# Splitting the second expert product of the last three batches into three fp32r products

## The chip, the cores and the metric

The kernel runs on one core of a Trainium2 chip. The metric is the device time of one execution in microseconds; lower is better.

## The reference

The input x has the shape (8, 512, 128). Each row is normalised, and the result xn feeds two branches. One is a gated Toeplitz branch (u and v by SiLU of a projection, a filter from a small network, a convolution along the sequence, an output projection). The other is a mixture of experts, of which this is the core:

```python
rw = jax.nn.softmax(x.mean(axis=1) @ Wr + br, axis=-1)      # one choice for each batch
tk_w, tk_i = jax.lax.top_k(rw_tok, TOP_K)                   # TOP_K = 2
tk_w = jax.nn.softmax(tk_w, axis=-1)
h = jax.nn.gelu(jnp.einsum('nd,edf->enf', x_flat, W1) + b1[:, None, :], approximate=False)
expert_out = jnp.einsum('enf,efd->end', h, W2) + b2[:, None, :]
out = jnp.einsum('ne,end->nd', cw, expert_out).reshape(b, s, d)
y = out + x                       # then a layer norm with gamma and beta
```

The output is x + s * silu(norm(y)), with s the other branch.

## The kernel before

The kernel is written for raw engines with semaphores. Each engine executes its own list in order, and an instruction that waits holds all that stand behind it on that engine. After a first phase (normalising, transposing, projecting, routing) comes a main loop over 64 steps. Step n belongs to batch b = n // 8, to one of two chosen experts, and to one of four blocks of 128 hidden units.

In step n TensorE executes `hidden(n + 2)` (the first product, three fp32r matmuls by the helper `three`, lines 935 to 937), then `expert_out(n)` (the second product, one fp32 matmul at line 1086, that shows as two records), and then what tables of numbers put at that step: `transpose_y` (line 1129, tables YT_AT), `transform_back` (line 1117, BACK_AT) and `mixed` (line 1141, S_AT). `three` splits each operand into a high part rounded to fp32r and the remainder, and adds hi·hi, hi·lo and lo·hi.

ScalarE computes `gelu(n)` from the PSUM bank that `hidden(n)` filled into a ring of four buffers (line 498), and between these the copies `w1_upper`, `experts_out` (yT, line 506), `odd_part` (line 514) and `gate_tanh` (line 521). There are two PSUM banks for the hidden products, so `hidden(n + 2)` waits for `gelu(n)`.

VectorE executes DVE_JOBS in the order of the numbers in that table, which are steps of the main loop. For a batch b these are: `w2` (line 703, multiplies the second weights by the expert's share), `sum` (`normalize_again` at line 692, the addition at line 887, and row statistics), `norm` (line 899, needs a root from GpSimd), `conv` (lines 876, 877 and 880, needs the inverse transform by TensorE and the copy by ScalarE), and `result` (lines 916, 919 and 922, needs the tanh by ScalarE). GpSimd executes POOL_JOBS: `w1_lower` (line 609), `gate_root` (lines 562 and 563) and `gate_affine` (lines 617 and 619). In the text below `sum(4)` is the job of batch 4.

Of the kernel before, what the change touches and what calls it, by code (L numbers as in the profile page):

```python
# [38 lines left out]
ALU = mybir.AluOpType  # L39
ACT = mybir.ActivationFunctionType  # L40
# [6 lines left out]
B, S, D = 8, 512, 128  # L47
E, F, TOPK = 8, 512, 2
# [30 lines left out]
TANH_AT = [21, 24, 31, 38, 46, 54, 64]  # L79


def in_order(at):

    return [job for _, job in sorted((tile, (kind, first + n)) for (kind, first), tiles in at.items()
                                     for n, tile in enumerate(tiles))]
# [8 lines left out]
    ("sum", 0): [15.5, 19.5, 26.3, 33.5, 42.1, 50.1, 58.1, 64.5],  # L94
    ("norm", 0): [16.7, 20.9, 27.8, 35, 43.3, 51.3, 59.3, 66],
    ("affine", B - 1): [67],
    ("result", 0): [26.7, 29.5, 32.4, 39.7, 48.5, 56, 63.5, 70]})
POOL_JOBS = in_order({
    ("w1", 1): [2.5, 10, 18, 26, 33, 41, 49],
    ("cs", 0): [5], ("layer", L): [3],  # L100
# [43 lines left out]
def build(nc, x, uv_w, o_w, pos_w, ln_w, ln_b, fc_w, out_ln_w, out_ln_b, out_w,  # L144
          W1, b1, W2, b2, Wr, br, gamma, beta, t_fwd, t_inv, t_lag, t_c128, t_c32, out):
    with ExitStack() as ctx:
# [3 lines left out]
        def sem(name):  # L150
            return ctx.enter_context(nc.semaphore(name))
# [10 lines left out]
        pm_hi = sb("pm_hi", [P, 2, NC, GB, D], F32R)  # L162
        pm_lo = sb("pm_lo", [P, 2, NC, GB, D], F32R)
# [3 lines left out]
        cs_hi = sb("cs_hi", [P, NC, 2, S], F32R)  # L167
        cs_lo = sb("cs_lo", [P, NC, 2, S], F32R)
# [87 lines left out]
        H_PS = bank[0:2]  # L256
        OUT_PS, EO_PS = bank[2:4]
# [39 lines left out]
            sem("idx_done"), sem("pick_done"), sem("pickT_ps"), sem("pickT_done"), sem("sel_ps"),  # L297
            sem("sel_done"))
        w1_hi_done, w1_split, w2_scaled = sem("w1_hi_done"), sem("w1_split"), sem("w2_scaled")
        h_ps, h_done, w2_mm = sem("h_ps"), sem("h_done"), sem("w2_mm")  # L300
        yT_done, y_ps, y_read = sem("yT_done"), sem("y_ps"), sem("y_read")
        rstd_done = sem("rstd_done")
        xn2_done, z_done, zg_done, th_done = sem("xn2_done"), sem("z_done"), sem("zg_done"), sem("th_done")
# [85 lines left out]
        def _(act_e):  # L389
# [262 lines left out]
        def _(dve):  # L652
# [44 lines left out]
            def w2_scale(b):  # L697

                dve.wait_ge(w2_in[b % 2], 16 * TOPK * (b // 2 + 1))
                if b == 0:  # L700
                    dve.wait_ge(sel_done, 1)
                for j in range(TOPK):
                    last = nc.vector.tensor_scalar(w2_s[:, b % 2, j], w2_s[:, b % 2, j],  # L703
                                                   cw_all[:, j, b:b + 1], None, ALU.mult)
                last.then_inc(w2_scaled, 1)

            def xn_lo(b):

# [203 lines left out]
            def result(b):  # L912
# [20 lines left out]
        def _(pe):  # L933
            def three(out_ps, w_hi, w_lo, m_hi, m_lo, start=True, stop=True):
                nc.tensor.matmul(out_ps, w_hi, m_hi, start=start, stop=False)  # L935
                nc.tensor.matmul(out_ps, w_hi, m_lo, start=False, stop=False)  # L936
                return nc.tensor.matmul(out_ps, w_lo, m_hi, start=False, stop=stop)  # L937
# [107 lines left out]
            for b in range(STEPS):  # L1045
                if b == LAYER_AT[0]:
# [3 lines left out]
                                     stop=True).then_inc(rpe_pe, 1)  # L1050
# [15 lines left out]
            def hidden(n):  # L1066

                b, j, c = n // HT, n % HT // FC, n % FC
                if n % FC == 0:
                    pe.wait_ge(w1_split, n // FC + 1)  # L1070
                if n >= 2:
                    pe.wait_ge(h_done, n - 1)
                col = slice(c * P, (c + 1) * P)
                three(H_PS[n % 2][:], w1_hi[:, b % 2, j, col], w1_lo[:, b % 2, j, col],
                      xT_hi[:, b], xT_lo[:, b]).then_inc(h_ps, 1)

            def expert_out(n):
# [119 lines left out]
```

## Time and profile before

| | us |
|---|---|
| median of 3 runs | 260.67 |
| lowest, highest | 260.37, 262.89 |
| the profiled execution | 262.89 |
| its span in the trace | 261.1 |

The span runs from the first to the last instruction of the trace; the profiled execution took 1.8 us more than its span, and it is the slowest of the three runs shown. On the page TensorE is busy for 86% of the span, VectorE for 62%, GpSimd for 41% and ScalarE for 38%.

### The profile page before, as it was taken

What the parts mean: (1) busy time and instruction counts of PE and PEld (TensorE: products, weight loads), DVE (VectorE), ACT (ScalarE), POOL (GpSimd) and SP (SyncE); (2) the same over time, 40 slices, a digit from 0 to 9 for tenths busy, and PEclk for the clock granted to TensorE, in tenths of its full rate; (3) what the DMA queues carried; (4) which work ended last, traced back from release to release, by engine and by line L of the source; (5) the groups of instructions that cost most, each with busy time, mean ns of one, the idle gap of its engine ahead of it and who ended that gap; (6) DMA issues with size and microseconds to landing.
All of it is one profiled execution on the core that took longest, in us unless ns stands there. A gap on an engine that the chain in (4) does not pass through costs nothing.

```text
span 261.1 us, 3020 instructions
## 1 busy us (share of the span) xinstructions
PE 223.6 (86%) x912; PEld 162.6 (62%) x912; DVE 163.2 (62%) x412; ACT 99.7 (38%) x172; POOL 106.4 (41%) x105
## 2 busy tenths in 40 slices
PE   0567979999949999999768999999869999999960
PEld 0346859896625687777444778777636686756650
DVE  2999973315170200799998488649999735452494
ACT  2226835626935624332205122342145325263400
POOL 1556642060591300349687224038583603501310
PEclk9999965555986999999979999999999999999995
DMA  8318400335173220020201400420503604010011
GB/s 209 99 44 320 206 0 0 113 96 145 42 212 153 80 83 0 9 71 0 50 30 48 115 18 25 121 82 0 122 0 96 189 0 121 0 40 3 1 40 40
DMA packets 25016, 19.72 MB, mean 76 GB/s; under 512 B 1368, under 2 KB 22528, under 8 KB 24616
## 3 DMA queue, kind: packets, MB, share of 16 engines
q1 hardware_dynamic: 24624, 19.23, 24.6%
q10 hardware_dynamic: 376, 0.30, 0.5%
q8 instruction: 7, 0.11, 0.2%
q14 instruction: 9, 0.07, 0.1%
HBM read 17.43 MB, written 2.10 MB: 75 GB/s over the span
## 4 chain that ended last, share of the span: by engine, by line
PE 51%; DVE 33%; POOL 6%; issue 5%; DMA 1%; ACT 1%; POOLq 0%; DVEq 0%; ACTq 0%
PE bank L1086 13%; PE bank L1117 8%; PE bank L935 7%; PE bank L937 7%; PE bank L936 7%; DVE yb L692 5%; DVE xn L683 3%; DVE zb L899 3%; PE bank L1014 3%; DVE stats L664 2%; DVE prod L735 2%; PE bank L1141 2%; DVE ystats L664 2%; POOL zb L617 2%; DVE prod L869 1%
## 5 line engine op out<-in xcount | busy, mean ns | idle before, releaser
L498 ACT ACTIVATE h_ring<-bank,b_sel 128x512 f32<-128x512 f32 x64 | 43.8, 686 | 64.0 <-PE bank L937 63.8
L1086 PE MATMUL bank<-h_ring,w_s 128*128 128x512 f32 x128 | 67.1, 609 | 0.5
L935 PE MATMUL bank<-xT_hi,w_hi 128*128 128x512 f32 x64 | 41.5, 648 | 2.3 <-ACT h_ring L498 2.0
L609 POOL TENSOR_TENSOR w_lo<-w_raw,w_hi 128x512 fp32r<-128x512 f32 x16 | 20.8, 1323 | 42.1 <-ACT w_hi L452 42.1
L1117 PE MATMUL bank<-inv_sb,Y 128*128 128x256 f32 x128 | 31.0, 396 | 5.4 <-POOL Y L602 4.4
L1117 PEld LDWEIGHTS bank<-inv_sb,Y 128*128 128x128 f32 x128 | 25.2, 199 | 12.8 <-POOL Y L602 5.2
L1086 PEld LDWEIGHTS bank<-h_ring,w_s 128*128 128x128 f32 x128 | 24.6, 195 | 8.5 <-issue 3.1
L936 PE MATMUL bank<-xT_lo,w_hi 128*128 128x512 f32 x64 | 26.4, 413 | 0.0
L937 PE MATMUL bank<-xT_hi,w_lo 128*128 128x512 f32 x64 | 26.4, 412 | 0.0
L601 POOL TENSOR_TENSOR Y<-prod 128x512 f32<-128x512 f32 x8 | 11.1, 1384 | 33.2 <-DVE prod L869 33.2
L935 PEld LDWEIGHTS bank<-xT_hi,w_hi 128*128 128x128 f32 x64 | 12.9, 201 | 12.3 <-issue 7.9
L703 DVE TENSOR_SCALAR w_s<-w_s,cw_all 128x512 f32<-128x512 f32 x16 | 12.4, 813 | 11.7 <-DMA w_s<-in_L_ffn_W 11.7
L692 DVE TENSOR_SCALAR yb<-x_ring,mv,rstd 128x128 f32<-128x128 f32 x32 | 18.9, 652 | 0.0
L947 PE MATMUL bank<-c,xn 128*128 128x128 f32 x32 | 7.5, 378 | 12.7 <-DVE xn L683 12.7
L865 DVE TENSOR_TENSOR prod<-bank,A_sb 128x512 f32<-128x512 f32 x8 | 5.4, 674 | 20.1 <-PE bank L937 20.1
L936 PEld LDWEIGHTS bank<-xT_lo,w_hi 128*128 128x128 f32 x64 | 12.9, 201 | 7.8 <-issue 7.2
L562 POOL TENSOR_SCALAR root<-ymv 128x4 f32<-128x4 f32 x8 | 2.2, 271 | 36.7 <-DVE ymv L667 36.7
L514 ACT ACTIVATE O_sb<-bank 128x256 f32<-128x256 f32 x8 | 3.1, 384 | 35.7 <-PE bank L1117 35.7
L899 DVE TENSOR_SCALAR zb<-yb,ymv,yrstd 128x128 f32<-128x128 f32 x32 | 13.8, 491 | 4.5 <-POOL yrstd L563 4.4
L935 PE MATMUL bank<-pm_hi,cs_hi 128*128 128x512 f32 x32 | 15.4, 482 | 0.7 <-DVE prod L866 0.7
L937 PEld LDWEIGHTS bank<-xT_hi,w_lo 128*128 128x128 f32 x64 | 12.7, 199 | 3.0
L947 PEld LDWEIGHTS bank<-c,xn 128*128 128x128 f32 x32 | 5.0, 194 | 14.4 <-DVE xn L683 14.3
(150 smaller groups left out, 447.9 us busy)
## 6 DMA issues: line engine op xcount, KB each, us to landing
x_ring<-in_L_attn_x SPq DMA_DIRECT2D x16, 256.0 KB, 3.3
w_raw<-in_L_ffn_W SPq DMA_DIRECT2D x16, 256.0 KB, 2.7
w_s<-in_L_ffn_W SPq DMA_DIRECT2D x16, 256.0 KB, 2.9
Y<-table_lag SPq DMA_DIRECT2D x1, 2048.0 KB, 9.2
out_dram<-x_ring SPq DMA_DIRECT2D x8, 256.0 KB, 2.3
inv_sb<-table_fwd SPq DMA_DIRECT2D x1, 1024.0 KB, 4.8
inv_sb<-table_inv SPq DMA_DIRECT2D x1, 1024.0 KB, 4.9
c<-table_c ACTq DMA_DIRECT2D x1, 202.0 KB, 2.8
```

What stands on the lines that cost most here:

```text
L498: nc.scalar.activation(h_ring[:, n % NH], H_PS[n % 2][:], ACT.Gelu, bias=b1_sel[:, c, j, b:b + 1]).then_inc(h_done, 1)
L601: nc.gpsimd.tensor_tensor(Y[:, q % KC, 0], prod[:, 0], prod[:, 2], ALU.subtract)
L609: nc.gpsimd.tensor_tensor(w1_lo[:, b % 2, j], w1_raw[:, j], w1_hi[:, b % 2, j], ALU.subtract).then_inc(w1_split, 1)
L692: last = nc.vector.tensor_scalar(yb[:, b % 2, t], x_ring[:, b % NX, t], mv[:, b, t, 0:1], rstd[:, b, t:t + 1], ALU.subtract, ALU.mult)
L703: last = nc.vector.tensor_scalar(w2_s[:, b % 2, j], w2_s[:, b % 2, j], cw_all[:, j, b:b + 1], None, ALU.mult)
L899: last = nc.vector.tensor_scalar(zb[:, b % 2, t], yb[:, b % 2, t], ymv[:, t, 0:1], yrstd[:, t:t + 1], ALU.subtract, ALU.mult)
L935: nc.tensor.matmul(out_ps, w_hi, m_hi, start=start, stop=False)
L936: nc.tensor.matmul(out_ps, w_hi, m_lo, start=False, stop=False)
L937: return nc.tensor.matmul(out_ps, w_lo, m_hi, start=False, stop=stop)
L947: last = nc.tensor.transpose(T_PS[b % NR][:, t * P:(t + 1) * P], xn[:, b % 2, t], ident)
L1086: nc.tensor.matmul(OUT_PS[:], w2_s[:, b % 2, j, c], h_ring[:, n % NH], start=(i == 0), stop=(i == HT - 1)).then_inc(w2_mm, 1)
L1117: last = nc.tensor.matmul(EO_PS[:, ri * S // 2:(ri + 1) * S // 2], Y[:, kc, ri, b % GB], inv_sb[:, kc, ri], start=(kc == 0), stop=(kc == K ...
```

## The change

For batches 5, 6 and 7 (steps 40 to 63) the second product is split like the first.

```diff
+SPLIT_FROM = 5
...
-    ("result", 0): [26.7, 29.5, 32.4, 39.7, 48.5, 56, 63.5, 70]})
+    ("result", 0): [26.7, 29.5, 32.4, 39.7, 48.5, 56, 63.5, 70],
+    ("h", HT * SPLIT_FROM): [n - 0.8 for n in range(HT * SPLIT_FROM, HT * B)]})
...
                 nc.scalar.activation(h_ring[:, n % NH], H_PS[n % 2][:], ACT.Gelu,
                                      bias=b1_sel[:, c, j, b:b + 1]).then_inc(h_done, 1)
+                if b >= SPLIT_FROM:
+
+                    if n == HT * SPLIT_FROM:
+                        act_e.wait_ge(vim_ps, KC * B // GB)
+                    nc.scalar.activation(h_hi[:, n % NH], H_PS[n % 2][:], ACT.Gelu,
+                                         bias=b1_sel[:, c, j, b:b + 1]).then_inc(h_hi_done, 1)
...
+                    if b == SPLIT_FROM:
+                        dve.wait_ge(vim_ps, KC * B // GB)
+                    for j in range(TOPK):
+                        last = nc.vector.tensor_scalar(w2_hi[:, b % 2, j], w2_s[:, b % 2, j],
+                                                       cw_all[:, j, b:b + 1], None, ALU.mult)
+                    step(last)
+                    for j in range(TOPK):
+                        last = nc.vector.scalar_tensor_tensor(
+                            out=w2_lo[:, b % 2, j], in0=w2_s[:, b % 2, j], scalar=cw_all[:, j, b:b + 1],
+                            in1=w2_hi[:, b % 2, j], op0=ALU.mult, op1=ALU.subtract)
                 last.then_inc(w2_scaled, 1)
+
+            def h_lower(n):
+
+                dve.wait_ge(h_hi_done, n - HT * SPLIT_FROM + 1)
+                if n == HT * SPLIT_FROM:
+                    dve.wait_ge(vim_ps, KC * B // GB)
+                nc.vector.tensor_tensor(h_lo[:, n % NH], h_ring[:, n % NH], h_hi[:, n % NH],
+                                        ALU.subtract).then_inc(h_split, 1)
...
+                if n - 2 >= HT * SPLIT_FROM:
+                    pe.wait_ge(h_hi_done, n - 1 - HT * SPLIT_FROM)
...
+                else:
+                    pe.wait_ge(h_split, n - HT * SPLIT_FROM + 1)
+                    three(OUT_PS[:], w2_hi[:, b % 2, j, c], w2_lo[:, b % 2, j, c],
+                          h_hi[:, n % NH], h_lo[:, n % NH],
+                          start=(i == 0), stop=(i == HT - 1)).then_inc(w2_mm, 1)
```

The high and low parts stand in memory that the forward transform no longer needs (`h_hi` and `h_lo` in pm_hi and pm_lo, `w2_hi` and `w2_lo` in cs_hi and cs_lo).

On VectorE, from the last products of the spectrum (prod) to the statistics of batch 4, this stands before:

```order
L869 TENSOR_TENSOR prod<-bank,A_sb 128x512
L703 TENSOR_SCALAR w_s<-w_s,cw_all 128x512 x2
L916 SCALAR_TENSOR_TENSOR th<-th,zb 128x512
L919 TENSOR_TENSOR th<-bank,th 128x512
L922 SCALAR_TENSOR_TENSOR x_ring<-th,x_ring 128x512
L692 TENSOR_SCALAR yb<-x_ring,mv,rstd 128x128 x4
L887 TENSOR_TENSOR yb<-bank,yb 128x512
```

and this with the change (L740 is `h_lower`, here for steps 40, then 41 and 42):

```order
L905 TENSOR_TENSOR prod<-bank,A_sb 128x512
L726 TENSOR_SCALAR cs_hi<-w_s,cw_all 128x512 x2
L730 SCALAR_TENSOR_TENSOR cs_lo<-w_s,cw_all,cs_hi 128x512 x2
L740 TENSOR_TENSOR pm_lo<-h_ring,pm_hi 128x512
L952 SCALAR_TENSOR_TENSOR th<-th,zb 128x512
L955 TENSOR_TENSOR th<-bank,th 128x512
L958 SCALAR_TENSOR_TENSOR x_ring<-th,x_ring 128x512
L740 TENSOR_TENSOR pm_lo<-h_ring,pm_hi 128x512 x2
L707 TENSOR_SCALAR yb<-x_ring,mv,rstd 128x128 x4
L923 TENSOR_TENSOR yb<-bank,yb 128x512
```

`w2(5)` grew from two instructions to four, and the subtraction of step 40 stands ahead of `result(3)`, those of steps 41 and 42 behind it. The next piece of VectorE's list with the change goes from `sum(4)` to the split of the weights of batch 6:

```order
L707 TENSOR_SCALAR yb<-x_ring,mv,rstd 128x128 x4
L923 TENSOR_TENSOR yb<-bank,yb 128x512
L679 BN_STATS ystats<-yb 128x6 x4
L682 BN_AGGR ymv<-ystats 128x2 x4
L740 TENSOR_TENSOR pm_lo<-h_ring,pm_hi 128x512 x2
L935 TENSOR_SCALAR zb<-yb,ymv,yrstd 128x128 x4
L912 TENSOR_TENSOR conv<-bank,O_sb 128x256
L913 TENSOR_TENSOR conv<-bank,O_sb 128x256
L916 TENSOR_TENSOR uT<-uT,conv 128x512
L740 TENSOR_TENSOR pm_lo<-h_ring,pm_hi 128x512
L726 TENSOR_SCALAR cs_hi<-w_s,cw_all 128x512 x2
```

The subtractions of steps 43 and 44 stand behind `sum(4)`, and that of step 45 behind `norm(4)` and `conv(4)`. Batches 5 and 6 have the same pattern.

On TensorE the steps 43 and 44 stand like this with the change (bank2 takes the second product; before there was one row L1086 in place of each three on bank2):

```order
L971 MATMUL bank1<-xT_hi,w1_hi 128x512
L972 MATMUL bank1<-xT_lo,w1_hi 128x512
L973 MATMUL bank1<-xT_hi,w1_lo 128x512
L971 MATMUL bank2<-pm_hi,cs_hi 128x512
L972 MATMUL bank2<-pm_lo,cs_hi 128x512
L973 MATMUL bank2<-pm_hi,cs_lo 128x512
L971 MATMUL bank0<-xT_hi,w1_hi 128x512
L972 MATMUL bank0<-xT_lo,w1_hi 128x512
L973 MATMUL bank0<-xT_hi,w1_lo 128x512
```

No instruction of TensorE changed its place among the others; only the second product has three instructions now.

## Rows read from the trace of the kernel before

**Rows 1.** The chain that ended last: start us, us, what.

```profile
198.20 0.86 PE bank L1086 x2
201.05 3.45 PE bank L1117 x16
246.14 0.70 DVE th L916
```

**Rows 2.** Busy time by stretch, steps 39 to 57 of the main loop.

```profile
core 0: us, PE busy (x) PEld busy (x) DVE busy (x) ACT busy (x) POOL busy (x), PEclk, DMA share, GB/s
191.70:238.40 46.70, 44.29 (x174) 30.24 (x174) 28.39 (x64) 21.17 (x34) 16.65 (x15) 1.00 0.22 63
```

**Rows 3.** Timeline of TensorE: second products of steps 41, 45, 54; a first product.

```profile
197.57 0.40 PE L936 MATMUL bank<-xT_lo,w_hi 128*128 128x512 f32 x1
197.80 0.40 PE L937 MATMUL bank<-xT_hi,w_lo 128*128 128x512 f32 x1
198.04 1.02 PE L1086 MATMUL bank<-h_ring,w_s 128*128 128x512 f32 x2
...
208.15 1.02 PE L1086 MATMUL bank<-h_ring,w_s 128*128 128x512 f32 x2
...
231.64 1.02 PE L1086 MATMUL bank<-h_ring,w_s 128*128 128x512 f32 x2
```

**Rows 4.** Timeline of VectorE from `w2(5)` to `conv(4)`.

```profile
192.07 2.08 DVE L703 TENSOR_SCALAR w_s<-w_s,cw_all 128x512 f32<-128x512 f32 x2
194.08 1.76 DVE L916 SCALAR_TENSOR_TENSOR th<-th,zb 128x512 f32<-128x512 f32 x1
...
197.21 3.06 DVE L692 TENSOR_SCALAR yb<-x_ring,mv,rstd 128x128 f32<-128x128 f32 x4
...
202.00 0.38 DVE L667 BATCH_NORM_AGGREGATE ymv<-ystats 128x2 f32<-128x6 f32 x4
203.85 1.11 DVE L899 TENSOR_SCALAR zb<-yb,ymv,yrstd 128x128 f32<-128x128 f32 x4 [1.47 <-POOL yrstd L563]
...
205.74 1.13 DVE L880 TENSOR_TENSOR uT<-uT,conv 128x512 f32<-128x512 f32 x1
```

**Rows 5.** Timeline of GpSimd from 189.

```profile
189.84 1.29 POOL L617 TENSOR_TENSOR zb<-zb,gam 128x512 f32<-128x512 f32 x1 [0.42 <-DVE zb L899]
...
193.83 1.46 POOL L602 TENSOR_TENSOR Y<-prod 128x512 f32<-128x512 f32 x1
...
197.59 2.59 POOL L609 TENSOR_TENSOR w_lo<-w_raw,w_hi 128x512 fp32r<-128x512 f32 x2 [2.30 <-ACT w_hi L452]
```

**Rows 6.** Timeline of VectorE where GpSimd is idle.

```profile
214.47 0.69 DVE L916 SCALAR_TENSOR_TENSOR th<-th,zb 128x512 f32<-128x512 f32 x1
215.19 0.69 DVE L919 TENSOR_TENSOR th<-bank,th 128x512 f32<-128x512 f32 x1
...
216.53 1.11 DVE L692 TENSOR_SCALAR yb<-x_ring,mv,rstd 128x128 f32<-128x128 f32 x4
...
228.35 0.87 DVE L703 TENSOR_SCALAR w_s<-w_s,cw_all 128x512 f32<-128x512 f32 x2
```

**Rows 7.** Timeline of VectorE: an earlier split beside GpSimd and alone; a product.

```profile
134.30 1.64 DVE L723 TENSOR_TENSOR pm_lo<-pm,pm_hi 128x512 fp32r<-128x512 f32 x1
...
141.57 0.69 DVE L723 TENSOR_TENSOR pm_lo<-pm,pm_hi 128x512 fp32r<-128x512 f32 x1
...
189.68 0.68 DVE L865 TENSOR_TENSOR prod<-bank,A_sb 128x512 f32<-128x512 f32 x1
```

**Rows 8.** Timeline of ScalarE around step 40.

```profile
193.03 1.25 ACT L498 ACTIVATE h_ring<-bank,b_sel 128x512 f32<-128x512 f32 x2
```

**Rows 9.** Stretches of one microsecond around two stalls of TensorE; columns as in rows 2.

```profile
74.00:75.00 1.00, 0.00 (x0) 0.00 (x0) 1.00 (x1) 0.57 (x1) 1.00 (x1) 1.00 0.70 201
...
81.00:82.00 1.00, 1.00 (x4) 0.81 (x3) 0.00 (x0) 0.06 (x1) 0.00 (x0) 0.50 0.01 0
...
192.00:193.00 1.00, 0.00 (x0) 0.00 (x0) 1.00 (x3) 0.50 (x1) 1.00 (x2) 1.00 0.00 0
```

More of the change, by code:

```diff
@@ L244, in build @@
         fmean, lmean, l0c = y1[:, 384:384 + L], y1[0:RG, 400:402], y1[0:RG, 416:416 + R]
+        h_hi, h_lo = (t[:].rearrange("p a c b d -> p (a c b d)").rearrange("p (n s) -> p n s", n=NH)
+                      for t in (pm_hi, pm_lo))
+        w2_hi, w2_lo = (t[:].rearrange("p c r k -> p (c r k)")
+                        .rearrange("p (a j c d) -> p a j c d", a=2, j=TOPK, c=FC) for t in (cs_hi, cs_lo))
         ident, same, sign = c128[:, 0:P], c128[:, P:2 * P], c128[:, 2 * P:2 * P + 4]
@@ L299, in build @@
         w1_hi_done, w1_split, w2_scaled = sem("w1_hi_done"), sem("w1_split"), sem("w2_scaled")
-        h_ps, h_done, w2_mm = sem("h_ps"), sem("h_done"), sem("w2_mm")
+        h_ps, h_done, h_hi_done, h_split, w2_mm = (
+            sem("h_ps"), sem("h_done"), sem("h_hi_done"), sem("h_split"), sem("w2_mm"))
         yT_done, y_ps, y_read = sem("yT_done"), sem("y_ps"), sem("y_read")
@@ L701, in w2_scale @@
                     dve.wait_ge(sel_done, 1)
-                for j in range(TOPK):
-                    last = nc.vector.tensor_scalar(w2_s[:, b % 2, j], w2_s[:, b % 2, j],
-                                                   cw_all[:, j, b:b + 1], None, ALU.mult)
-                last.then_inc(w2_scaled, 1)
+                if b < SPLIT_FROM:
+                    for j in range(TOPK):
+                        last = nc.vector.tensor_scalar(w2_s[:, b % 2, j], w2_s[:, b % 2, j],
+                                                       cw_all[:, j, b:b + 1], None, ALU.mult)
[4 more added lines that the diff above has]
+                        last = nc.vector.tensor_scalar(w2_hi[:, b % 2, j], w2_s[:, b % 2, j],
+                                                       cw_all[:, j, b:b + 1], None, ALU.mult)
+                    step(last)
+                    for j in range(TOPK):
+                        last = nc.vector.scalar_tensor_tensor(
+                            out=w2_lo[:, b % 2, j], in0=w2_s[:, b % 2, j], scalar=cw_all[:, j, b:b + 1],
+                            in1=w2_hi[:, b % 2, j], op0=ALU.mult, op1=ALU.subtract)
+                last.then_inc(w2_scaled, 1)
+            def h_lower(n):
[4 more added lines that the diff above has]
+                                        ALU.subtract).then_inc(h_split, 1)
             def xn_lo(b):
@@ L926, in _ @@
             jobs = {"w2": w2_scale, "eps": layer_eps, "spread": layer_spread, "layer": layer_norm,
-                    "products": products, "conv": convolved, "split": split_fold,
+                    "h": h_lower, "products": products, "conv": convolved, "split": split_fold,
                     "sum": gate_sum, "norm": gate_norm, "affine": gate_affine, "result": result}
@@ L1085, in expert_out @@
                 j, c = i // FC, i % FC
-                nc.tensor.matmul(OUT_PS[:], w2_s[:, b % 2, j, c], h_ring[:, n % NH],
-                                 start=(i == 0), stop=(i == HT - 1)).then_inc(w2_mm, 1)
+                if b < SPLIT_FROM:
+                    nc.tensor.matmul(OUT_PS[:], w2_s[:, b % 2, j, c], h_ring[:, n % NH],
+                                     start=(i == 0), stop=(i == HT - 1)).then_inc(w2_mm, 1)
+                else:
+                    pe.wait_ge(h_split, n - HT * SPLIT_FROM + 1)
+                    three(OUT_PS[:], w2_hi[:, b % 2, j, c], w2_lo[:, b % 2, j, c],
+                          h_hi[:, n % NH], h_lo[:, n % NH],
+                          start=(i == 0), stop=(i == HT - 1)).then_inc(w2_mm, 1)
             def transform(q):
```

## The prediction

> **What bounds the kernel now.** I read the chain of waits first. In the stretch that the change touches it goes through TensorE nearly without a break, one second product of 0.86 us after the other; it enters from ScalarE at 193 [rows 8] and leaves for VectorE at 246.14, where `result(6)` begins [rows 1]. So TensorE's time per step is the bound for steps 40 to 63. The table by stretch shows how near the others are: in 46.7 us TensorE is busy for 44.3, VectorE for 28.4, ScalarE for 21.2 and GpSimd for 16.7, at full clock [rows 2]. VectorE has 18.3 us free there. Behind 246.14 about 15 us of a serial tail follow, in which TensorE has little part.
>
> **What TensorE saves.** In the timeline the fp32r matmuls of a first product start 0.23 us apart (197.57, 197.80), though each record lasts 0.40, and the fp32 product that follows starts 0.24 us behind the last one [rows 3]; on the chain that product costs 0.86 us [rows 1]. Three fp32r matmuls are then 3 x 0.23 = 0.69 us. The saving is 0.17 us for each of 24 steps, 4.1 us, if nothing else is late.
>
> **What ScalarE gets.** A second gelu for each of 24 steps. Two behind each other took 1.25 us [rows 8], so one more costs about 0.6, and 0.6 x 24 = 14.4 us. ScalarE then has some 2 x 0.6 = 1.2 to 1.3 us of gelu in a step of at least 0.69 + 0.69 = 1.38 us. Where TensorE has nothing but steps, ScalarE is almost full, but each batch also has an inverse transform of 3.45 us on TensorE [rows 1], in which it catches up. The PSUM bank is freed 0.6 us later; TensorE has a second product, a first product and another second product (2.1 us) between filling it and needing it again. I take zero for that, and half a microsecond where the copy of yT falls between (step 48).
>
> **What VectorE gets.** First `h_lower`, 24 subtractions with both inputs in SBUF. The nearest row is the split of pm, same form and shape: 0.69 us alone and 1.64 beside GpSimd [rows 7]. I take 0.7, and 0.8 to 0.9 where GpSimd is busy. Second, `w2` in batches 5 to 7: the two multiplications stay (0.87 us alone, 2.08 beside GpSimd [rows 4, 6]), and two three-operand instructions come on top. Such a one took 0.69 alone and 1.76 beside GpSimd [rows 4, 6], so +1.4 us for a pair, up to 2.5 or more. Together 24 x 0.7 + 3 x 1.4 = 21 us of new work against 18.3 us of free time. But the sum matters less than the order: TensorE now waits in every step for VectorE, and VectorE executes in order. Whatever stands between two subtractions is a delay of TensorE, beyond a lead of one or two steps. I therefore follow VectorE's list from 192.07, when it is free for `w2(5)` in both kernels, and compare the start of the second product of a step with that of before.
>
> *Steps 40 and 41.* The multiplications of `w2(5)` end at 192.07 + 2.08 = 194.15, as before. The first three-operand instruction stands where `result(3)` stood, beside GpSimd's L602 that lasts until 195.29 [rows 5], and I give it the same 1.7: 195.8. The second 0.7: 196.5. `h_lower(40)` 0.7: 197.2. `result(3)`, three instructions 0.72 apart and alone [rows 6], 2.1: 199.3. `h_lower(41)` 0.7: 200.0. So step 41's second product starts at 200.1 and not at 198.04 [rows 3]: **+2.1**. Were GpSimd no hindrance, it would be +1.0.
>
> *Steps 42 to 45.* `h_lower(42)`: 200.7. `sum(4)` took from 197.21 to 202.38, 5.2 us, beside GpSimd's w1 subtractions; alone its first part takes 1.1 and not 3.06 [rows 4, 6], so 3.2 in all. These subtractions now start later, with ScalarE's copies, and meet part of it: I take 4.4, to 205.1. `h_lower` of 43 and 44, 1.3: 206.4; in that time GpSimd delivers the root, for which VectorE waited 1.47 before [rows 4]. `norm(4)` 1.1: 207.5. `conv(4)` 1.9 as before [rows 4]: 209.4. `h_lower(45)` 0.9: 210.3. Step 45 starts at 210.4 and not at 208.15 [rows 3]: **+2.25**. The inverse transform of step 42 lies beside this and covers steps 43 and 44.
>
> *Steps 46 to 54.* Behind step 45 stand an inverse transform and `mixed` (3.3 + 0.8), and VectorE gets ahead. TensorE leads until step 50, and gains 0.17 a step less the half microsecond at step 48: step 50 is 1.6 late. The same pattern comes again: `sum(5)` from 222.3, 4.4; two subtractions 1.2; a wait of 0.3 for the root and `norm(5)` 1.1; `conv(6)` 1.8; `h_lower(53)` 0.8: 231.9. `w2(7)` 2.1 (0.87 + 0.7 + 0.6) and `h_lower(54)` 0.6: 234.6. Step 54 starts at 234.7 and not at 231.64 [rows 3]: **+3.1**.
>
> *Steps 55 to 63 and the tail.* There is no inverse transform until the end, so a step would be 1.38 us; but `result(5)` (2.1), `sum(6)` (3.2, alone) and `norm(6)` (1.1) now stand between the subtractions, eight steps of 0.65 between them: 11.6 us on VectorE, against 8 x 1.38 + 0.4 + 0.8 = 12.2 on TensorE. Neither gains on the time before. The last subtraction ends at about 249.0, and `result(6)`, which stands behind it, begins at 249.3 and not at 246.14 [rows 1]: **+3.2**. From there the tail of 15 us is as it was.
>
> The sum: 261.1 + 3.2 = 264.3 us of span, 266.1 for an execution like the profiled one. That one is 2.2 above the median of the three runs; against the median it is 260.67 + 3.2 = 263.9 us.
>
> **The rivals.** *A, covered.* VectorE's additions fit into its free time, the lead of a step or two is enough, and TensorE keeps its 4.1 us: 256.6. For it: VectorE waits long in steps 46, 50 and 57, and 21 us is my own estimate, of which 2 or 3 go if GpSimd is rarely in the way. Against it: between two subtractions stand up to 4 us of other work (norm, conv) and 3 to 5 (sum), and the first 8 us of the stretch have no free time at all on VectorE [rows 4]. Chance 0.12.
>
> *B, half covered.* The same as my forecast with the lower price at each place (+1.0 at step 41, `sum` at 3.2 in all three batches), so that TensorE's saving balances: -2.5 to +1.5, 258.2 to 262.2. Chance 0.16.
>
> *C, GpSimd in the way.* One subtraction takes 0.69 alone and 1.64 beside GpSimd [rows 7], which is busy for 36% of the stretch [rows 2]. 24 x 0.36 x 0.95 = 8.2 us more; I have put in about 2 of these already, and perhaps two thirds of the rest are on the path: +4, so 268. It decides from the point where a subtraction meets GpSimd in more than a few steps. Chance 0.14. The Trainium skill, in SBUF — State Buffer, section "SBUF: two separate sides", says that VectorE and GpSimd share one port pair, that a VectorE instruction with two SBUF inputs needs it against a GpSimd instruction that reads SBUF, and that the later one "fully blocks". By that rule the two rows are a wait of the one for the other's end, each of the subtractions is exposed to it, and the addition would be the one of this rival; by the trace, a product with one input in PSUM stayed at 0.68 us while L617 began beside it [rows 5, 7], which agrees.
>
> *D, the clock.* TensorE was idle for 3.5 us around 75, and the granted clock then was 0.50 (1.2 GHz), still so from 81 to 82 with TensorE busy; the stall around 192, of 2 us, left it at 1.00 (2.4 GHz) [rows 9]. A step at the low clock costs about 1.4 us more, and such a stretch has two: +3, so 267. The stalls I expect are 1 to 1.4 us each, but the first three lie close behind one another at 192 to 200. Chance 0.08.
>
> *E, no faster product.* If the three matmuls don't follow at 0.23, TensorE saves nothing. As VectorE leads at most places, this costs only about 1 us more: it lies within the forecast's range.
>
> **How the numbers follow.** The forecast with its own range of +1.5 to +5.3 (262.2 to 266.0), bounds from GpSimd being rarely or often in the way, has 0.50. About 1% (2.6 us) is what a measurement of this kernel can tell from no change, so the borders are 258.1 and 263.3. Faster: A, and a little of B, 0.13. Within: most of B, and the lower quarter of the forecast, 0.29. Slower: the rest of the forecast, C and D, 0.58. The range for 8 in 10 leaves out A and the far end of C and D together: 258.5 to 269.
>
> **What would show it.** TensorE: the second product as three records 0.23 us apart; waits for VectorE's subtraction in front of it at steps 41, 45, 53 and 54, 1 to 1.5 us each, and none at steps 46 to 50. VectorE busy for about 50 of the 50 us from 192, its waits gone there. ScalarE in no wait list of TensorE beyond a microsecond or so. `result(6)` begins 3 us later; the tail behind it keeps its 15 us. The forecast is wrong if VectorE shows idle time in that stretch of 10 us or more, if its subtractions last over 1 us on average, or if the clock row shows a stretch at the lower level between 192 and 245.

## The result and the profile after

The changed kernel takes 270.14 us (median of 4 runs, 268.58 to 271.22) and the kernel before 260.52 us (4 runs). The ratio is 1.0335, with a 95% interval of 1.0251 to 1.0419: 3.4% slower, 9.6 us by these medians, where 3.2 us were forecast. (The ratio also counts two later runs of the changed kernel, of 267.75 and 269.04 us, and leaves out a slow one of 279.86, so it stands a little below the quotient of the medians.) It is slower through the wait that was forecast; the size is three times as large, and outside the range of 258.5 to 269.

The span of the profiled execution is 269.5 us. The first phase and the first steps took 2.9 us less in this execution than in that of before, before any changed instruction runs: `w2(5)` begins at 189.16 and not at 192.07 [rows 4]. Times of steps are therefore counted from the start of `w2(5)`. So counted, to the end of VectorE's last instruction, the kernel before takes 66.2 us and the changed one 77.5: 11.3 us more.

The busy times of the changed kernel, from its page, in the first row; the other two are its costliest groups of the new work (columns: busy us and mean ns of one, then idle time in front and what ended it):

```profile
PE 222.8 (83%) x936; PEld 167.1 (62%) x936; DVE 186.3 (69%) x442; ACT 112.6 (42%) x196; POOL 111.1 (41%) x105
...
L971 PE MATMUL bank<-pm_hi,cs_hi 128*128 128x512 f32 x56 | 26.8, 478 | 9.1 <-DVE pm_lo L740 7.3
...
L740 DVE TENSOR_TENSOR pm_lo<-h_ring,pm_hi 128x512 fp32r<-128x512 f32 x24 | 21.6, 922 | 4.4 <-ACT pm_hi L513 4.3
```

VectorE is busy for 23 us more. The 24 subtractions take 21.6 us: 0.92 us each on average, and not 0.7. TensorE now waits for them.

The timeline of TensorE shows where (in brackets the idle time in front and what ended it); these rows answer to [rows 3], second products of steps 41, 45, 50, 53, 54 and 55:

```profile
198.07 0.47 PE L971 MATMUL bank<-pm_hi,cs_hi 128*128 128x512 f32 x1 [1.48 <-DVE pm_lo L740]
...
209.72 0.47 PE L971 MATMUL bank<-pm_hi,cs_hi 128*128 128x512 f32 x1 [2.00 <-DVE pm_lo L740]
210.03 0.40 PE L972 MATMUL bank<-pm_lo,cs_hi 128*128 128x512 f32 x1
210.26 0.40 PE L973 MATMUL bank<-pm_hi,cs_lo 128*128 128x512 f32 x1
...
223.24 0.40 PE L971 MATMUL bank<-pm_hi,cs_hi 128*128 128x512 f32 x1
...
233.91 0.77 PE L971 MATMUL bank<-pm_hi,cs_hi 128*128 128x512 f32 x1 [2.91 <-DVE pm_lo L740]
...
236.75 0.76 PE L971 MATMUL bank<-pm_hi,cs_hi 128*128 128x512 f32 x1
...
239.45 0.63 PE L971 MATMUL bank<-pm_hi,cs_hi 128*128 128x512 f32 x1
```

In the kernel before, the second products of steps 50 and 53 and VectorE's last instruction stand here:

```profile
221.97 1.02 PE L1086 MATMUL bank<-h_ring,w_s 128*128 128x512 f32 x2
230.09 1.02 PE L1086 MATMUL bank<-h_ring,w_s 128*128 128x512 f32 x2
257.61 0.69 DVE L922 SCALAR_TENSOR_TENSOR x_ring<-th,x_ring 128x512 f32<-128x512 f32 x1
```

At full clock three fp32r matmuls follow one another at 0.23 to 0.31 us, as assumed. The waits at steps 41, 45 and 53 are where the prediction had them; the one that it had at step 54 does not show. The wait of step 41 is within its 1 to 1.5 us, those of steps 45 and 53 are longer. The timeline of VectorE tells why:

```profile
189.16 2.08 DVE L726 TENSOR_SCALAR cs_hi<-w_s,cw_all 128x512 fp32r<-128x512 f32 x2
191.28 2.31 DVE L730 SCALAR_TENSOR_TENSOR cs_lo<-w_s,cw_all,cs_hi 128x512 fp32r<-128x512 f32 x2
193.51 0.68 DVE L740 TENSOR_TENSOR pm_lo<-h_ring,pm_hi 128x512 fp32r<-128x512 f32 x1
...
196.16 3.45 DVE L740 TENSOR_TENSOR pm_lo<-h_ring,pm_hi 128x512 fp32r<-128x512 f32 x2
...
204.87 1.11 DVE L935 TENSOR_SCALAR zb<-yb,ymv,yrstd 128x128 f32<-128x128 f32 x4 [0.93 <-POOL yrstd L578]
...
207.83 1.75 DVE L740 TENSOR_TENSOR pm_lo<-h_ring,pm_hi 128x512 fp32r<-128x512 f32 x1
...
221.08 1.77 DVE L740 TENSOR_TENSOR pm_lo<-h_ring,pm_hi 128x512 fp32r<-128x512 f32 x1
...
232.02 1.75 DVE L740 TENSOR_TENSOR pm_lo<-h_ring,pm_hi 128x512 fp32r<-128x512 f32 x1
...
254.53 0.69 DVE L952 SCALAR_TENSOR_TENSOR th<-th,zb 128x512 f32<-128x512 f32 x1 [1.83 <-ACT th L536]
...
266.00 0.69 DVE L958 SCALAR_TENSOR_TENSOR x_ring<-th,x_ring 128x512 f32<-128x512 f32 x1
```

A subtraction takes 0.68 us alone (193.51) and 1.75 where it meets GpSimd: those of steps 41 and 42 (3.45 for the pair), 45, 50 and 53; that of step 63 takes 1.07. GpSimd's timeline shows the other half of the meetings:

```profile
196.11 2.96 POOL L624 TENSOR_TENSOR w_lo<-w_raw,w_hi 128x512 fp32r<-128x512 f32 x2 [3.73 <-ACT w_hi L461]
...
207.44 1.59 POOL L634 TENSOR_TENSOR zb<-zb,bet 128x512 f32<-128x512 f32 x1
...
231.63 1.59 POOL L634 TENSOR_TENSOR zb<-zb,bet 128x512 f32<-128x512 f32 x1
...
249.87 2.28 POOL L632 TENSOR_TENSOR zb<-zb,gam 128x512 f32<-128x512 f32 x1 [1.23 <-DVE zb L935]
252.22 1.61 POOL L634 TENSOR_TENSOR zb<-zb,bet 128x512 f32<-128x512 f32 x1
```

The subtraction of step 45 ends at 209.58 and that of step 53 at 233.77, each 0.55 us behind the end of GpSimd's addition (209.03 and 233.22); the pair of steps 41 and 42 ends at 199.61, 0.54 us behind GpSimd's pair (199.07). So a long subtraction looks like a short one that starts late: its length goes by how long GpSimd's instruction still lasts.

The subtractions of steps 45 and 53 come right behind `norm` and `conv`, and that is when GpSimd does the affine that `norm` releases: the order of the list makes them meet in batches 4 and 5. At the end it is GpSimd that pays. Beside the subtractions of steps 61 and 62, which stay short (1.29 us for the pair at 249.70), the affine of batch 6 takes 3.9 us in place of 2.5 (1.27 + 1.26 in the trace of before) and holds the tanh and `result(6)`. The 1.59 us of the two additions L634 above are not a price of the subtractions: beside `conv`'s product the addition of batch 4 took 1.60 in the kernel before as well.

Last, the granted clock, in stretches of the changed kernel (columns as in rows 2). Behind the stall of 2.9 us ahead of step 53 it is at the lower level (0.50, 1.2 GHz) for 6 us:

```profile
230.00:234.00 4.00, 1.09 (x6) 0.61 (x4) 3.97 (x6) 1.69 (x4) 2.87 (x2) 0.91 0.00 0
234.00:240.00 6.00, 6.00 (x14) 4.30 (x15) 4.99 (x9) 2.62 (x5) 0.00 (x0) 0.50 0.01 1
```

### The profile page after: what moved, and what is told of

It reads as the page before. It is cut to its first block, busy times and chain, and to the rows that moved or that the text cites. A ratio compares the mean times of both kernels' runs of the same rounds, so it can differ in the third digit from the quotient of the medians.

```text
span 269.5 us, 3165 instructions
## 1 busy us (share of the span) xinstructions
PE 222.8 (83%) x936; PEld 167.1 (62%) x936; DVE 186.3 (69%) x442; ACT 112.6 (42%) x196; POOL 111.1 (41%) x105
## 4 chain that ended last, share of the span: by engine, by line
DVE 45%; PE 36%; POOL 7%; issue 6%; ACT 3%; DMA 1%; POOLq 0%; DVEq 0%; ACTq 0%
PE bank L971 6%; PE bank L1125 6%; DVE yb L707 6%; PE bank L973 6%; PE bank L972 6%; PE bank L1161 5%; DVE zb L935 4%; DVE pm_lo L740 4%; DVE xn L698 3%; PE bank L1050 3%; DVE ystats L679 2%; DVE stats L679 2%; DVE yb L923 2%; DVE prod L771 2%; DVE prod L901 2%
## 5 line engine op out<-in xcount | busy, mean ns | idle before, releaser
L1125 PE MATMUL bank<-h_ring,w_s 128*128 128x512 f32 x80 | 42.4, 612 | 0.1
L624 POOL TENSOR_TENSOR w_lo<-w_raw,w_hi 128x512 fp32r<-128x512 f32 x16 | 22.0, 1394 | 42.7 <-ACT w_hi L461 42.7
L971 PE MATMUL bank<-xT_hi,w_hi 128*128 128x512 f32 x64 | 36.7, 573 | 2.3 <-ACT h_ring L507 2.2
L971 PE MATMUL bank<-pm_hi,cs_hi 128*128 128x512 f32 x56 | 26.8, 478 | 9.1 <-DVE pm_lo L740 7.3
L740 DVE TENSOR_TENSOR pm_lo<-h_ring,pm_hi 128x512 fp32r<-128x512 f32 x24 | 21.6, 922 | 4.4 <-ACT pm_hi L513 4.3
L972 PE MATMUL bank<-pm_lo,cs_hi 128*128 128x512 f32 x56 | 22.7, 405 | 0.0
L973 PE MATMUL bank<-pm_hi,cs_lo 128*128 128x512 f32 x56 | 22.6, 403 | 0.0
L971 PEld LDWEIGHTS bank<-pm_hi,cs_hi 128*128 128x128 f32 x56 | 10.9, 195 | 17.7 <-issue 11.8
L577 POOL TENSOR_SCALAR root<-ymv 128x4 f32<-128x4 f32 x8 | 3.2, 402 | 40.7 <-DVE ymv L682 40.7
L1125 PEld LDWEIGHTS bank<-h_ring,w_s 128*128 128x128 f32 x80 | 15.7, 197 | 4.2 <-issue 0.5
```

Source lines behind the costliest of these rows:

```text
L624: nc.gpsimd.tensor_tensor(w1_lo[:, b % 2, j], w1_raw[:, j], w1_hi[:, b % 2, j], ALU.subtract).then_inc(w1_split, 1)
L740: nc.vector.tensor_tensor(h_lo[:, n % NH], h_ring[:, n % NH], h_hi[:, n % NH], ALU.subtract).then_inc(h_split, 1)
```

## The experiments

My theory after the result: the loss is the subtraction in VectorE's ordered list, waited for closely by TensorE, and two thirds of it come from the price of a subtraction beside GpSimd. The rivals: the order of the list alone; ScalarE's second gelu; the split of the weights; the clock. All ratios are to the kernel before on the same chip, 95% intervals in brackets. "From `w2(5)`" is the time from there to the end of VectorE's last instruction, in one trace: 66.2 us before, 77.5 with the change. These single values carry perhaps 1 us (the kernel before has 66.2 in its trace and 67.3 with GpSimd quiet in experiment 3, at medians within 0.1%).

**1. Without the subtractions.**

```diff
-    ("h", HT * SPLIT_FROM): [n - 0.8 for n in range(HT * SPLIT_FROM, HT * B)]})
...
-                    pe.wait_ge(h_split, n - HT * SPLIT_FROM + 1)
+                    pe.wait_ge(h_hi_done, n - HT * SPLIT_FROM + 1)
...
-                          h_hi[:, n % NH], h_lo[:, n % NH],
+                          h_hi[:, n % NH], h_hi[:, n % NH],
```

Expected: 

> The change with its 24 subtractions on VectorE taken out: the third fp32r product of a second product reads the high part of h in place of the low part, and waits for ScalarE's second gelu instead of VectorE. It leaves out the low part of h; TensorE and ScalarE do the same work as with the change, and the four-instruction split of the weights stays. Theory (the loss is the subtractions standing in VectorE's ordered list): TensorE keeps most of its 4.1 us, less about 1 us at step 40, so about 3 us faster than the kernel before, ratio 0.985 to 0.995. Rival (ScalarE's second gelu or slow fp32r products hold TensorE): still slower than before, ratio 1.01 or more.

Measured: 258.33 us, ratio 0.993 (0.9883 to 0.9978); from `w2(5)` 65.3 us. The second gelu, the split of the weights and the fp32r products are all still there, and the kernel is 0.7% faster than before, inside the range of the theory. So none of these makes the loss; the subtractions and the wait for them do. Of TensorE's 4.1 us about half (0.7%, 1.8 us) arrive.

**2. The second gelu and the subtractions on the kernel before.** The fp32 product and the weights scaled in place come back:

```diff
-                        last = nc.vector.tensor_scalar(w2_hi[:, b % 2, j], w2_s[:, b % 2, j],
-                                                       cw_all[:, j, b:b + 1], None, ALU.mult)
...
+                    last = nc.vector.tensor_scalar(w2_s[:, b % 2, j], w2_s[:, b % 2, j],
+                                                   cw_all[:, j, b:b + 1], None, ALU.mult)
...
                     pe.wait_ge(h_split, n - HT * SPLIT_FROM + 1)
-                    three(OUT_PS[:], w2_hi[:, b % 2, j, c], w2_lo[:, b % 2, j, c],
-                          h_hi[:, n % NH], h_lo[:, n % NH],
-                          start=(i == 0), stop=(i == HT - 1)).then_inc(w2_mm, 1)
+                    nc.tensor.matmul(OUT_PS[:], w2_s[:, b % 2, j, c], h_ring[:, n % NH],
+                                     start=(i == 0), stop=(i == HT - 1)).then_inc(w2_mm, 1)
```

Expected: 

> The second gelu and the 24 subtractions with their waits, but the second product stays one fp32 matmul on h_ring and w2 is scaled in place as before. Theory (VectorE's list): the delays at steps 41, 45, 50 to 54 and 61 to 63 come all the same, without the 1.4 us or more of each weight split; slower than before by 7 to 10 us, ratio 1.025 to 1.04. Rival (the weight split or the fp32r products cost it): within 1% of before.

Measured: 269.12 us, ratio 1.0302 (1.0213 to 1.039); from `w2(5)` 75.3 us; a subtraction takes 899 ns on average. Nearly the whole loss is there with nothing of the new product, within the range of the theory. The rival that the split of the weights or the new product costs it falls.

**3. GpSimd quiet, with the change and without.** The same edit in both kernels:

```diff
-                    nc.gpsimd.tensor_tensor(w1_lo[:, b % 2, j], w1_raw[:, j], w1_hi[:, b % 2, j],
-                                            ALU.subtract).then_inc(w1_split, 1)
+                    k = F if b < 6 else 8
+                    nc.gpsimd.tensor_tensor(w1_lo[:, b % 2, j, 0:k], w1_raw[:, j, 0:k],
+                                            w1_hi[:, b % 2, j, 0:k], ALU.subtract).then_inc(w1_split, 1)
...
+                t, k = (NT, D) if b < 4 else (1, 8)
+                step(nc.gpsimd.tensor_tensor(zb[:, b % 2, 0:t, 0:k], zb[:, b % 2, 0:t, 0:k],
+                                             bcast(gam[:, 0:k].unsqueeze(1), [P, t, k]), ALU.mult))
```

(the addition of beta likewise.) This leaves out most of the gate affine of batches 4 to 6 and of the low part of w1 for batches 6 and 7, so only its time is of use. Expected with the change: 

> The change, with GpSimd quiet in the stretch: its gate affine of batches 4 to 6 and its subtraction of w1 for batches 6 and 7 work on 8 columns only. It leaves out most of that work. Theory C (one subtraction beside a GpSimd instruction takes 1.7 us and not 0.7, and slows GpSimd in turn): at least eight subtractions drop from 1.7 to 0.7 us; the changed kernel gains 6 to 9 us more than the kernel before does from the same edit. Rival (the order of the list alone): the gain is that of the kernel before to within 2 us.

Expected without: 

> The control: the kernel before with the same quiet GpSimd (most of the gate affine of batches 4 to 6 and of the w1 subtraction for batches 6 and 7 left out). TensorE is the bound there, so all theories expect little: 0 to 2 us faster, by the affine of batch 6 (2.5 us) that stands on the way to the tail.

Measured: 260.87 us with the change, ratio 1.0018 (0.9978 to 1.0059), and 260.56 us without, ratio 1.0007 (0.9959 to 1.0055). From `w2(5)`: 67.2 and 67.3 us. The changed kernel gains 9.3 us by the medians from an edit that gives the kernel before nothing. Its subtractions, in the row by shape, are all short now:

```profile
L742 DVE TENSOR_TENSOR pm_lo<-h_ring,pm_hi 128x512 fp32r<-128x512 f32 x24 | 15.8, 683 | 3.2 <-ACT pm_hi L513 3.1
```

The gain is at the upper end of what theory C said. Its count was not: it expected eight or more subtractions to drop from 1.7 us, and five did (those of steps 41, 42, 45, 50 and 53; that of step 63 dropped from 1.07). 24 x (0.922 - 0.683) is 5.7 us. The rest of the 9.3 may be the tanh that GpSimd delivered late, `sum(5)` and the products of `conv` beside it, and the clock; no run takes these apart.

**4. One operand in PSUM.** All work is done, GpSimd's too; only the place of the full-precision gelu changes:

```diff
+                if n >= HT * SPLIT_FROM + 2:
+                    act_e.wait_ge(h_split, n - 2 - HT * SPLIT_FROM + 1)
+                h_out = h_ring[:, n % NH] if b < SPLIT_FROM else V_RI[n % 2][:]
-                nc.scalar.activation(h_ring[:, n % NH], H_PS[n % 2][:], ACT.Gelu,
+                nc.scalar.activation(h_out, H_PS[n % 2][:], ACT.Gelu,
...
-                nc.vector.tensor_tensor(h_lo[:, n % NH], h_ring[:, n % NH], h_hi[:, n % NH],
+                nc.vector.tensor_tensor(h_lo[:, n % NH], V_RI[n % 2][:], h_hi[:, n % NH],
```

Expected: 

> The change with the full-precision gelu of batches 5 to 7 written to the two PSUM banks that the forward transform has left free, so that a subtraction has one input in PSUM and one in SBUF; the first gelu of a step then waits for the subtraction two steps before. All work is done, GpSimd's too. Theory C (two inputs in SBUF against GpSimd): the subtractions fall to 0.7 us on average, GpSimd's affine to 1.3 us, and the time comes to that of the quiet GpSimd, 259 to 262 us, ratio 0.995 to 1.005. Rival (any load of VectorE in its list costs this, or GpSimd work slows it whatever the operands): ratio 1.02 or more.

Measured: 263.29 us, ratio 1.0114 (1.0051 to 1.0178). That is outside both expectations, halfway from that of theory C to that of its rival. From `w2(5)` 69.9 us, 7.6 less than with the change, 3.7 more than before. What theory C said of the subtractions came: they take 0.68 us on average. The row by shape, and the two engines where `conv(4)` and `norm(4)` release GpSimd:

```profile
L745 DVE TENSOR_TENSOR pm_lo<-bank,pm_hi 128x512 fp32r<-128x512 f32 x24 | 15.8, 681 | 3.7 <-ACT pm_hi L518 3.6
```

```profile
205.19 1.22 DVE L921 TENSOR_TENSOR uT<-uT,conv 128x512 f32<-128x512 f32 x1
206.34 0.68 DVE L745 TENSOR_TENSOR pm_lo<-bank,pm_hi 128x512 fp32r<-128x512 f32 x1
```

```profile
205.95 1.60 POOL L639 TENSOR_TENSOR zb<-zb,bet 128x512 f32<-128x512 f32 x1
```

From 206.34 to 207.02 the subtraction executes inside GpSimd's addition and is as short as alone, while the product just in front of it, with both inputs in SBUF, took 1.22. With the change the subtraction at the same place took 1.75. So it isn't GpSimd's activity as such, but two inputs in SBUF beside it.

What keeps this version from the time of experiment 3 is, at least in part, other work of VectorE beside GpSimd. The first part of `sum(4)` and of `sum(5)` here, and then with GpSimd quiet:

```profile
197.18 2.62 DVE L712 TENSOR_SCALAR yb<-x_ring,mv,rstd 128x128 f32<-128x128 f32 x4
219.10 2.46 DVE L712 TENSOR_SCALAR yb<-x_ring,mv,rstd 128x128 f32<-128x128 f32 x4
```

```profile
195.29 1.11 DVE L709 TENSOR_SCALAR yb<-x_ring,mv,rstd 128x128 f32<-128x128 f32 x4
216.24 1.10 DVE L709 TENSOR_SCALAR yb<-x_ring,mv,rstd 128x128 f32<-128x128 f32 x4
```

These two places alone are 2.9 us; the two traces differ by 2.7 from `w2(5)`, with smaller terms going both ways.

**5. The order of the list.**

```diff
-    ("h", HT * SPLIT_FROM): [n - 0.8 for n in range(HT * SPLIT_FROM, HT * B)]})
+    ("h", HT * SPLIT_FROM): [n - 1.7 for n in range(HT * SPLIT_FROM, HT * B)]})
```

Expected: 

> The change with every subtraction 0.9 step earlier in VectorE's list (n - 1.7 in place of n - 0.8), nothing else: the subtraction of step 45 then stands ahead of norm(4) and conv(4), that of 41 and 42 ahead of or right behind result(3). If the order of the list is the main cost, TensorE's waits at steps 45 and 53 go and it gains 4 us or more against the change (ratio below 1.02). If the subtractions' length beside GpSimd is the main cost, it stays within 2 us of the change, and VectorE's waits for ScalarE grow.

Measured: 268.27 us, ratio 1.0312 (1.0249 to 1.0375); from `w2(5)` 76.5 us. The wait of VectorE for ScalarE's second gelu grows from 4.3 to 7.5 us, as the second theory said, and the median stays within 2 us of the change (268.27 and 270.14). TensorE's waits at steps 45 and 53 did go, as the first theory said, but one of 2.7 us stands at step 54 in their place: behind `conv` the subtractions of steps 46 and 54 now stand, and they take 1.75 and 1.74 us. The meeting went to the next step's subtraction. Moving the subtractions forward by a step doesn't mend it. This doesn't show that no order would.

**6. The wait loosened.** As experiment 2, but TensorE waits for the gelu alone, and ScalarE waits for the subtraction of four steps back:

```diff
-                    pe.wait_ge(h_split, n - HT * SPLIT_FROM + 1)
+                    pe.wait_ge(h_hi_done, n - HT * SPLIT_FROM + 1)
...
                     act_e.wait_ge(w2_mm, n - NH + 1)
+                if n >= HT * SPLIT_FROM + NH:
+                    act_e.wait_ge(h_split, n - NH - HT * SPLIT_FROM + 1)
```

Expected: 

> The second gelu and the 24 subtractions on top of the kernel before (fp32 second product, weights scaled in place), as in the run where that product waited for the subtraction, but with TensorE waiting for the gelu alone; ScalarE waits for the subtraction four steps back before it overwrites the ring. If TensorE's close wait for VectorE is what costs, most of the 3% of that run goes (ratio 1.005 to 1.015, the rest by VectorE being late with the tail). If the load on VectorE and GpSimd costs it wherever the wait stands, the ratio stays at 1.025 or more.

Measured: 263.72 us, ratio 1.012 (1.008 to 1.016); from `w2(5)` 70.7 us, 4.6 less than in experiment 2. The subtractions are as long as there (908 ns). So the same long subtractions cost 3.0% when the next product waits for each and 1.2% when it needn't. The loss needs two things together: a long subtraction, and a wait close behind it.

**7. The clock.** Unused matmuls fill TensorE's stalls:

```diff
+                    if n in (45, 53):
+                        pe.wait_ge(vim_read, KC * B // GB)
+                        for k in range(8 if n == 53 else 4):
+                            nc.tensor.matmul(V_RI[0][:], w2_hi[:, b % 2, j, c], xT_hi[:, b],
+                                             start=True, stop=True)
                     pe.wait_ge(h_split, n - HT * SPLIT_FROM + 1)
```

Expected: 

> The change with idle time of TensorE filled: 4 fp32r matmuls into a free PSUM bank ahead of the wait of step 45 and 8 ahead of that of step 53, whose results nobody reads. Theory D (clock): the granted clock no longer falls behind step 53, and the time falls by 1.5 to 3 us against the change. Rival (VectorE leads there at either clock): no difference beyond 1 us.

Measured: 268.66 us, ratio 1.0366 (1.0291 to 1.044), against 1.0335 of the change: no difference that shows. The clock did stay up:

```profile
230.00:236.00 6.00, 3.62 (x15) 2.41 (x14) 5.96 (x9) 3.06 (x5) 1.09 (x1) 1.00 0.00 1
```

and from `w2(5)` it took 76.0 us, 1.5 less than the change's 77.5. In the traces this difference lies behind step 53: the subtraction of step 53 ends 44.6 us behind the start of `w2(5)` with the change and 44.4 here, `result(6)` starts at 65.4 and 63.9. And with the change the second product of step 55 starts 2.70 us behind that of step 54, at the lower clock (236.75 and 239.45), where it is 1.45 here. So the two traces give the clock some 1.3 us of the 11.3; the medians are 1.5 us apart, the ratios don't show it, and neither expectation is decided. The clock isn't the main cause.

This trace differs from that of the change in one more thing. The subtractions of steps 41 and 42 didn't meet GpSimd here, but `sum(4)` behind them did:

```profile
194.26 1.29 DVE L740 TENSOR_TENSOR pm_lo<-h_ring,pm_hi 128x512 fp32r<-128x512 f32 x2
195.47 3.07 DVE L707 TENSOR_SCALAR yb<-x_ring,mv,rstd 128x128 f32<-128x128 f32 x4
```

With the change it was 3.45 for the pair and 1.10 for `sum(4)` (199.54). The sums are near each other, 4.4 and 4.6 us. So which instruction of VectorE meets GpSimd's subtraction of w1 isn't fixed by the program alone; in both traces one did, at nearly the same cost.

**8. The last batch alone.** `SPLIT_FROM = 7`, for the change and for the version of experiment 4.

```diff
-SPLIT_FROM = 5
+SPLIT_FROM = 7
```

Expected of the change: 

> The change with SPLIT_FROM = 7, for steps 56 to 63 alone. VectorE's list has result(5), sum(6), norm(6) and result(6) there, and GpSimd only its affine of batch 6, which meets the subtractions of steps 61 to 63. TensorE can save 8 x 0.17 = 1.4 us; by the trace of the change the three subtractions beside GpSimd and the later tanh cost 2 to 3 us. Expected ratio 1.00 to 1.01; if a third of the loss goes with each batch, 1.011.

Expected of the other: 

> The version with the full-precision gelu in PSUM, for steps 56 to 63 alone. Without the collision of operands TensorE's 1.4 us should show in part: ratio 0.995 to 1.002, and 0.5% or more below the run with the subtraction's two inputs in SBUF.

Measured: 262.84 us, ratio 1.0087 (1.0058 to 1.0117), and 260.92 us, ratio 1.002 (0.9987 to 1.0053). Both are within what was expected, though 1.0087 doesn't part the first expectation from its alternative of a third of the loss. The operand in PSUM is worth 0.7% here. Even then the 1.4 us that TensorE could save in eight steps don't arrive: the kernel is at best level with that before.

**9. Two products in place of three.**

```diff
-                    pe.wait_ge(h_split, n - HT * SPLIT_FROM + 1)
-                    three(OUT_PS[:], w2_hi[:, b % 2, j, c], w2_lo[:, b % 2, j, c],
-                          h_hi[:, n % NH], h_lo[:, n % NH],
-                          start=(i == 0), stop=(i == HT - 1)).then_inc(w2_mm, 1)
+                    nc.tensor.matmul(OUT_PS[:], w2_hi[:, b % 2, j, c], h_hi[:, n % NH],
+                                     start=(i == 0), stop=False)
+                    nc.tensor.matmul(OUT_PS[:], w2_lo[:, b % 2, j, c], h_hi[:, n % NH],
+                                     start=False, stop=(i == HT - 1)).then_inc(w2_mm, 1)
```

with one gelu for each step, written to `h_hi`. Expected: 

> The second product of batches 5 to 7 in two fp32r matmuls: it leaves out the low part of h wholly, with its subtraction, the second gelu and the third matmul; the weights stay split. TensorE saves 0.86 - 0.46 = 0.40 us in each of 24 steps, 9.6 us, ScalarE and VectorE do as before but for the split of the weights. Expected 8 us less than before at best, 4 to 8 us with the waits at step 40 and for the root and tanh: ratio 0.97 to 0.985. Rival (ScalarE's or VectorE's lists, not TensorE, hold the stretch once it is shorter): ratio 0.99 as without the subtractions.

Measured: 252.96 us, ratio 0.9703 (0.9632 to 0.9774); from `w2(5)` 60.4 us, 5.8 less than before. It is the fastest version run, 7 us faster than the kernel before by the medians, and pays with precision: h enters at fp32r. Of 9.6 us that TensorE could save, 5.8 arrive in the trace, within the expected 4 to 8. In its trace no subtraction is left, and TensorE has no wait of a microsecond or more between step 41 and the end of the steps.

## Why the prediction was wrong

The wait for VectorE's ordered list was forecast and came; its price was wrong. The step that failed is the term of the sum for `h_lower`: "I take 0.7, and 0.8 to 0.9 where GpSimd is busy". Beside GpSimd it is 1.75, near to the upper of the two rows that I had (1.64, [rows 7]), and the average is 0.92. A second term was put at nothing: what VectorE's new work does to GpSimd. Point by point, counted from `w2(5)`, the second product or instruction later than before:

| | forecast | measured |
|---|---|---|
| step 41 | 2.1 | 2.9 |
| step 45 | 2.25 | 4.5 |
| step 50 | 1.6 | 4.2 |
| step 53 | 1.9 | 6.7 |
| step 54 | 3.1 | 8.0 |
| `result(6)` | 3.2 | 11.3 |
| the end | 3.2 | 11.3 |

*TensorE's saving:* right. The three products follow at 0.23 us, and experiments 1 and 9 turn it into time once the subtraction is gone.

*ScalarE's second gelu:* right, it costs nothing that shows (experiment 1).

*The weights' split:* right at `w2(5)`. I put 2.4 for the three-operand pair, the trace has 2.31. In batch 6 the pair took 1.42 us.

*The subtraction beside GpSimd:* wrong, as said. At steps 41, 42, 45, 50 and 53 the error is 0.85 to 1.1 us each time, and at 41, 45 and 53 TensorE has no lead to swallow it. I had given these places 0.7 to 0.9, and in rival C treated a meeting as chance, 36% of the time. For steps 45 and 53 it isn't chance: `norm` releases GpSimd's affine, and their subtraction starts 3 us behind the start of `norm` in the list, so they meet in both batches.

*Up to step 45* two more terms were off. `sum(4)` was too dear by 1.3 us (3.1 us to the start of the next subtraction, and not 4.4), as the subtractions of steps 41 and 42 met GpSimd in its place. And `norm(4)` waited 0.93 us for the root, where I had none. So 2.25 became 4.5.

*GpSimd slowed in turn:* missing from the sum. I had left the tail as it was behind the last subtraction; the affine of batch 6 took 3.9 us and not 2.5, and `result(6)` waited 1.8 us for the tanh, where the forecast had it 0.3 behind the last subtraction. GpSimd's root instructions, too, were longer (last section): each `norm` waited 0.93 us for the root, against 0.30 in experiment 4.

*From step 50 to 53:* wrong in size. `sum(5)` began 3.4 us later than forecast (33.6 us behind the start of `w2(5)`, not 30.2), with the collided subtractions of steps 41, 42, 45 and 50 in front of it. From its start to the end of the subtraction of step 53 the forecast had 9.6 us and the trace has 11.0 (222.78 to 233.77): 0.95 of the difference is that subtraction, 0.6 a longer wait for the root (0.93 in place of 0.3). The forecast's 1.6 at step 50 doesn't follow from its own terms either: 2.25 - 5 x 0.17 + 0.5 is 1.9.

*From step 54 to the end:* 3.3 us, where the forecast had 0.1. The last subtraction ends 16.1 us behind that of step 54 (236.58 to 252.69), and not 14.4; that is 1.7, of which some 1.3 go with the lower clock (experiment 7). The wait for the tanh makes the other 1.5. The walk for this part was also loose: it counts eight steps where there are nine (55 to 63), and the 249.0 for the last subtraction is no sum of the terms that it shows.

*Rival C* gave 268 at 0.14, and its mechanism is the one that decided; 268 is also nearer to the 270.1 than the forecast or the time of any other rival. But its working doesn't give the loss. It had 8.2 us of longer subtractions by an average, and 5.7 came, nearly all in five places. It left out the root, the tanh and the clock, which add to the loss here. The rule of the Trainium skill (SBUF — State Buffer, section "SBUF: two separate sides") is that the pair of ports is held for a whole instruction and that a VectorE instruction with two SBUF inputs needs it against a GpSimd instruction that reads SBUF. The traces agree: 0.68 us with one input in PSUM, 1.75 with both in SBUF at the same place, and the long ones of steps 45 and 53 end 0.55 us behind the end of GpSimd's instruction.

*Rival D*, the clock, came true as an event (6 us at 1.2 GHz behind step 53), and as a cost of some 1.3 us by two traces, where it had 3 (experiment 7). That stretch is also one of the prediction's own signs of being wrong; another, subtractions of over 1 us on average, did not come (0.92). *Rivals A and B* are refused by the time.

Where experiment 4 takes the collisions of the subtractions away, what is left is 3.7 us in the trace against 66.2. That is near the 3.2 that the walk gave, but by errors that cancel at least in part: it is one trace, that version waits in ScalarE too, and terms of the walk were off both ways, as said. It is no proof of the rest of the walk.

## What to carry to other kernels

When a fast operand has to be prepared by another engine, price the preparation beside its neighbours, not alone, and look in that engine's list for what releases them: two pieces of work that hang on the same releaser can meet every time, as steps 45 and 53 did here. A preparation that the bound engine waits for in every step costs its whole length whenever the lead is gone. Slack of a few steps (experiment 6) or an operand in PSUM (experiment 4) each took away more than half of the loss here. If the precision allows, the variant without the preparation is worth trying first: it was the only one that gained more than 1% (3.0%).

## What the runs showed of the hardware

A meeting can cost either side. GpSimd's small root instructions, of 4 columns, took 0.57 and 1.32 us in the changed kernel where a subtraction ran beside them, and 0.23 and 1.04 with the operand in PSUM:

```profile
202.85 0.57 POOL L577 TENSOR_SCALAR root<-ymv 128x4 f32<-128x4 f32 x1 [3.78 <-DVE ymv L682]
203.51 1.32 POOL L578 TENSOR_TENSOR yrstd<-root,minus_half 128x4 f32<-128x4 f32 x1
```

```profile
202.00 0.23 POOL L582 TENSOR_SCALAR root<-ymv 128x4 f32<-128x4 f32 x1 [2.80 <-DVE ymv L687]
202.31 1.04 POOL L583 TENSOR_TENSOR yrstd<-root,minus_half 128x4 f32<-128x4 f32 x1
```

The first is the changed kernel, the second that of experiment 4. And the stall of 2.0 us ahead of step 39's products, alike in both kernels, left the clock at 1.00 in the trace of before [rows 9], while in that of the changed kernel the matmuls behind it were at the lower level for about 3 us (0.63 us where 0.40 is usual; the granted clock is 0.50 from 193 to 195):

```profile
190.85 0.50 PE L971 MATMUL bank<-xT_hi,w_hi 128*128 128x512 f32 x1 [2.00 <-ACT h_ring L507]
...
193.58 0.63 PE L973 MATMUL bank<-xT_hi,w_lo 128*128 128x512 f32 x1
```

The same idle time can thus cost the clock in one execution and not in the other.
